# A vision block on one core: scaling split over two engines, scattering issued later, and implied waits of TensorE left out

## What was changed

Three edits. (1) The scaling of a normalised tile is divided: VectorE takes feature chunks 0 and 1, GpSimd chunks 2 and 3; each waits for the ring slot to be free and adds one to the semaphore, so its readers wait for twice the count. VectorE does its half directly behind the inverse deviation. (2) GpSimd issues the first scattering of a tile after it has added the squares of the coming tile instead of before. (3) In the routed tiles three waits of TensorE are left out (for all but the last tile, or for all), since waits that it has made earlier in its own order imply them.

```diff
+    BY_DVE = 2
...
-            engine.wait_ge(ln.out_done, t + 1 - READY)
+            engine.wait_ge(ln.out_done, 2 * (t + 1 - READY))
+
+    def home_free(engine, t):
+        if t >= RING:
+            gone = t - RING
+            engine.wait_ge(rows_turned, QT * (gone + 1))
+            engine.wait_ge(residual_done, gone + 1)
+            if gone in LATER:
+                n = LATER.index(gone)
+                engine.wait_ge(kept_out[n % 2], 16 * (n // 2 + 1))
+            else:
+                engine.wait_ge(gu_done, HC * (EARLY.index(gone) + 1))
...
-                    nc.gpsimd.tensor_tensor(normed[:, t % RING, :, 0:w], ln.centred[:, :, 0:w],
-                                            ln.inv[:, 0:w].unsqueeze(1).to_broadcast([P, KC, w]),
+                    nc.gpsimd.tensor_tensor(normed[:, t % RING, BY_DVE:KC, 0:w], ln.centred[:, BY_DVE:KC, 0:w],
+                                            ln.inv[:, 0:w].unsqueeze(1).to_broadcast([P, KC - BY_DVE, w]),
                                             ALU.mult).then_inc(ln.out_done, 1)
...
                     add_normed(t + 1)
-                    scatter(t, 0, P)
                     if coming:
                         ln.pool_sum_squares(pool, t + 2 - READY, width(t + 2))
+                    scatter(t, 0, P)
                     scatter(t, 1, P)
...
                         first = held[i] * HIDDEN
-                        pe.wait_ge(rows_t_done, i + 1)
-                        if i >= 2:
-                            pe.wait_ge(hid_done_b, i - 1)
+                        if i + 1 == ROUTED_TILES:
+                            pe.wait_ge(rows_t_done, i + 1)
...
-                        pe.wait_ge(hid_t_done, i + 1)
+                        if i + 1 == ROUTED_TILES:
+                            pe.wait_ge(hid_t_done, i + 1)
...
+                def scale(t):
+                    dve.wait_ge(ln.inv_done, t + 1 - READY)
+                    home_free(dve, t)
+                    w = width(t)
+                    nc.vector.tensor_tensor(normed[:, t % RING, 0:BY_DVE, 0:w], ln.centred[:, 0:BY_DVE, 0:w],
+                                            ln.inv[:, 0:w].unsqueeze(1).to_broadcast([P, BY_DVE, w]),
+                                            ALU.mult).then_inc(ln.out_done, 1)
...
                         ln.dve_inv(dve, t + 2 - READY, width(t + 2))
+                        scale(t + 2)
```

More of the change, by code:

```diff
@@ L1529, in _ @@
                 for n, t in enumerate(LATER):
-                    sp.wait_ge(ln.out_done, t + 1 - READY)
+                    sp.wait_ge(ln.out_done, 2 * (t + 1 - READY))
                     sp.dma_start(kept[n, :, :, 0:width(t)],
@@ L1573, in scale @@
                     pool.wait_ge(ln.inv_done, t + 1 - READY)
[L1574 to L1581, removed]
+                    home_free(pool, t)
                     w = width(t)
-                    nc.gpsimd.tensor_tensor(normed[:, t % RING, :, 0:w], ln.centred[:, :, 0:w],
-                                            ln.inv[:, 0:w].unsqueeze(1).to_broadcast([P, KC, w]),
+                    nc.gpsimd.tensor_tensor(normed[:, t % RING, BY_DVE:KC, 0:w], ln.centred[:, BY_DVE:KC, 0:w],
+                                            ln.inv[:, 0:w].unsqueeze(1).to_broadcast([P, KC - BY_DVE, w]),
                                             ALU.mult).then_inc(ln.out_done, 1)
```

## What the kernel has to compute

```python
flat = x.reshape(-1, Hs)                       # x: layer-normed tokens
g = flat @ shared_gate.T
u = flat @ shared_up.T
shared_out = jax.nn.sigmoid(g) * u @ shared_down.T
weights = jax.nn.softmax(flat @ router_w.T, axis=-1)
top_w, top_idx = jax.lax.top_k(weights, TOPK)
...
ge = jnp.einsum('nh,eih->nei', xb, wg)         # xb, wg, wu, wd in bfloat16
ue = jnp.einsum('nh,eih->nei', xb, wu)
he = jax.nn.sigmoid(ge) * ue
de = jnp.einsum('nei,ehi->neh', he, wd)
routed = (comb[:, :, None] * de).sum(axis=1)
return x + shared_out + routed
```

## Where the time went without the edit

| | |
|---|---|
| time of three runs, us | 1507.34, 1510.52, 1512.65 |
| time of the profiled execution, us | 1506.87 |
| its span, us | 1504.7 |
| granted TensorE clock, mean | 0.976 |
| TensorE matmul busy | 1352.4 us (90%) |
| VectorE busy | 843.4 us (56%) |
| ScalarE busy | 711.4 us (47%) |
| GpSimd busy | 549.0 us (36%) |

### Its profile

One profiled execution on the slowest core, in us unless ns is written; L12 is line 12 of the kernel. 1 busy time (PEld: TensorE's weight loads), 2 busy tenths in 40 slices (PEclk: granted clock), 3 DMA queues, 4 the chain that ended last, 5 costly groups with the idle time before them and its releaser, 6 DMA issues. The chain is left out here.

```text
span 1504.7 us, 28825 instructions
## 1 busy us (share of the span) xinstructions
PE 1352.4 (90%) x9933; PEld 1100.4 (73%) x9957; DVE 843.4 (56%) x2168; ACT 711.4 (47%) x1540; POOL 549.0 (36%) x525
## 2 busy tenths in 40 slices
PE   0789898999999999999999978499999989999998
PEld 0788667888888888888888856367677655555675
DVE  7999635555555555555555444355555454555454
ACT  4466535555555555455555434356556424444100
POOL 3888511111111101111111118467776412222675
PEclk9999998999999999999999979799999999999999
DMA  8000299200000000000000108510111133332464
GB/s 233 2 1 1 84 386 385 97 0 0 0 0 0 0 0 0 0 0 0 0 0 0 40 1 189 114 46 29 42 44 45 40 128 106 104 105 93 136 215 146
DMA packets 71692, 105.75 MB, mean 70 GB/s; under 512 B 7824, under 2 KB 56144, under 8 KB 71360
## 3 DMA queue, kind: packets, MB, share of 16 engines
q1 hardware_dynamic: 57872, 69.80, 13.9%
q0 software_dynamic: 13744, 34.94, 8.3%
HBM read 48.79 MB, written 64.59 MB: 75 GB/s over the span
## 5 line engine op out<-in xcount | busy, mean ns | idle before, releaser
L565 POOL TENSOR_TENSOR ln_out<-ln_centred,ln_inv 128x1024 f32<-128x1024 f32 x16 | 38.0, 2374 | 355.9 <-PE bank L841 333.6
L1029 ACT COPY prob_t<-turned 128x512 f32<-128x512 f32 x128 | 75.2, 587 | 186.5 <-PE turned L750 186.5
L822 PE MATMUL bank<-qkv_input_hi,qk_weights_hi 128*128 128x256 f32 x512 | 156.1, 305 | 0.0
L458 PE MATMUL s4d_acc<-mix,prod_re 128*128 128x128 f32 (+1 forms) x512 | 100.8, 279 | 55.9 <-DVE mix L422 44.9
L822 PE MATMUL bank<-qkv_input_lo,qk_weights_hi 128*128 128x256 f32 x512 | 145.0, 283 | 0.0
L822 PE MATMUL bank<-qkv_input_hi,qk_weights_lo 128*128 128x256 f32 x512 | 144.9, 283 | 0.0
L458 PEld LDWEIGHTS s4d_acc<-mix,prod_re 128*128 128x128 f32 x512 | 78.8, 194 | 57.8 <-issue 44.8
L1022 ACT ACTIVATE prob<-scores,neg_max 128x257 f32<-128x257 f32 x256 | 119.5, 478 | 2.5 <-DVE neg_max L1140 2.5
L495 POOL TENSOR_TENSOR ln_pair<-ln_square 128x512 f32<-128x512 f32 (+1 forms) x33 | 42.5, 1287 | 211.0 <-ACT ln_square L517 210.8
L822 PEld LDWEIGHTS bank<-qkv_input_hi,qk_weights_hi 128*128 128x128 f32 x512 | 97.8, 191 | 3.7 <-issue 3.7
L1140 DVE TENSOR_REDUCE neg_max<-scores 128x2 f32<-128x514 f32 x128 | 82.9, 687 | 30.6 <-PE scores L740 29.6
(11 more groups left out here) (314 smaller groups left out, 3729.6 us busy)
## 6 DMA issues: line engine op xcount, KB each, us to landing
expert_rows_by_region<-zeros SPq DMA_DIRECT2D x34, 1024.0 KB, 10.7
expert_rows<-expert_rows_by_region SPq DMA_DIRECT2D x72, 128.0 KB, 2.0
expert_out_by_tile<-expert_out POOLq DMA_DIRECT2D x72, 128.0 KB, 2.0
out<-store SPq DMA_DIRECT2D x32, 256.0 KB, 2.6
coef<-in_x SPq DMA_DIRECT2D x4, 1024.0 KB, 15.7
gate<-in_gate POOLq DMA_DIRECT2D x4, 704.0 KB, 10.7
up<-in_up POOLq DMA_DIRECT2D x4, 704.0 KB, 22.7
kept_normed<-normed_ring SPq DMA_DIRECT2D x5, 512.0 KB, 2.6
```

The source lines that it names most:

```text
L458: nc.tensor.matmul(out, prod_re[:, half, k].rearrange("p a b -> p (a b)"), moving, start=True, stop=False)
L822: ins = nc.tensor.matmul(proj[:, query, :], ws[:, which, k, cols], xs[:, k, :], start=(k == 0 and n == 0), stop=(k == KC - 1 and n == 2))
L1029: nc.scalar.copy(prob_t[:, u % 2], turned[:]).then_inc(turn_stored, 1)
```

## On the chip

The changed kernel takes 1490.54 us (median of 4 runs, 1486.13 to 1493.70) against 1509.79 us of the kernel before (4 runs beside it, 1507.34 to 1512.65).

What follows compares the result with a forecast made beforehand. The prediction took TensorE to bound both changed stages, so only its waits counted. From 1510.5 us it took 6.5 us for the first expert stage and 1.5 us for the routed tiles, giving 1502.5 us, range 1494 to 1509.

Steps and rivals of the forecast that it cites:

- The direction: Whole kernel: faster by over 0.3% with chance 0.70, within 0.3% 0.23, slower 0.07.
- the term of the routed tiles: Routed tiles: the removed waits were already implied, so little is gained; 1.5 us credited over 72 tiles.
- the one gap of a tile: Routed tiles: TensorE's only gap is 0.33 us ahead of the turned hidden rows, behind a register load that stays.
- The first expert stage, 6.5 us forecast: Layer norm's second matmul: GpSimd's sum starts about 0.95 us sooner in 1.60 us waits; 6.5 us over the stage.
- The expected follow-up: First expert stage: the routing mask comes sooner by as much as GpSimd's add, so the gain is not lost there.
- The halved scaling, credited with nothing: First expert stage: scaling is off TensorE's path, GpSimd standing idle 2.90 us before its 2.35 us scaling; no gain credited.
- the microsecond forecast: First expert stage: GpSimd's half of the scaling frees GpSimd about a microsecond earlier.
- The other side, about 1516 us if the halves shut each other out: First expert stage: halves exclude each other, delaying mask or hidden products 0.5 us in each of 15 tiles; about 1516 us.

## Afterwards

### Why the prediction was wrong: the routed tiles

The forecast was 1502.5 us, with 6.5 us gained in the first expert stage and 1.5 us in the routed tiles; the kernel took 1490.54 us. The direction was right, the first stage was right in its mechanism and gained 4.2 us, and the term of the routed tiles was about nine times too small. **The main cause of the gain is the waits left out of the routed tiles**: with those waits alone put back the kernel took 1503.83 us, 0.9952 of before instead of 0.987, and the routed stage 184.75 us instead of 169.92.

**The routed tiles, 1.5 us forecast, 13.2 us measured: the step that failed.** The argument was that the waits were already met, and that the one gap of a tile, ahead of turning the hidden rows, stood behind a register load that stays. The waits were met, and that gap was the largest; the conclusion was false. A wait that is met still has to be issued, and the waits came to two instructions of their own per tile. The page counts 139 instructions more with the waits back, and the tile takes 2.53 us instead of 2.31. Either of the two extra instructions alone costs 0.11 to 0.13 us per tile, and so does the one made by three met waits put at quite other places of the tile. So the price goes by instruction and hardly by place, and a good part of it comes due not where the instruction stands but in the gap behind the register load. The gap is where the lag of the whole tile comes out: with one wait instruction more ahead of turning the expert rows, 0.79 us passed between the product with up and turning the hidden rows instead of 0.67 us.

The lag exists because a tile of TensorE's stream holds a register load and 11 instructions that work out addresses, one for each of the 11 matmuls with gate, up and down. With these taken out (every tile then uses one expert's weights) and all three waits left in, the tile took 2.24 us and the gap was gone (0.60 us from up to turning, the product's own length). So the waits are free where TensorE's issue has lead, and cost 0.11 to 0.13 us an instruction where it has none.

The starts of the sequencer's instructions in the traces show how the price comes about. In a steady tile of the kernel before there are 18: three of the register load, 11 for addresses and four waits; in the changed kernel there are 16. From one start to the next it is, in the median, 0.65 us for the three of the load together, 0.11 to 0.12 us for one that works out an address and 0.11 to 0.13 us for a wait, in every kernel that has these instructions. One turn of them takes as long as the tile, so an instruction more lengthens the tile by its own step: 0.11 us for each of the two waits that went. Of the changed kernel's tile of 2.31 us the load takes 0.65 us and the addresses 1.32 us, so both use up the lead. By an estimate from these steps, leaving out either one alone would bring the turn below the 2.24 us of the tile without both; neither was run alone.

The Trainium skill, "Perfetto Trace Analysis", in its sections "Sequencer Loop" and "Per-engine timelines", describes how instructions for an engine are put into a queue in which they wait for their semaphores, while one that only the sequencer executes holds the sequencer through its wait. The trace agrees: without register instructions the sequencer came to the wait ahead of turning the expert rows 1.35 us before the first of these matmuls started, so its steps were hidden; in the changed kernel it was 0.41 us, and in the gap behind the register load that lead was used up.

**A second sign was overlooked.** The forecast looked for idle time in front of the weight loads. In the kernel before, the product with down started 0.24 us behind the turning of the hidden rows, against 0.17 us without the wait between them. Turning the expert rows, four such matmuls instead of three, takes 0.22 us to the next step. So the starts of the steps showed a second loss of some 0.07 us already, right at one of the waits.

**The first expert stage, 6.5 us forecast, 4.2 us measured: right in its mechanism, too large by what other tiles took back.** GpSimd was to add the squares of the coming tile before it issues a scattering, so that TensorE waits less for the sum. TensorE's waits for GpSimd's sum of squares fell from 17.0 to 10.4 us over the whole stage, 6.6 us. The expected follow-up also held: the routing mask, TensorE's next wait, came sooner along with the sum, because VectorE's comparison ends 0.15 us behind GpSimd's add in either kernel. With the scaling put back to GpSimd alone, these waits and the length of the stage stayed (304.15 us), so the later scattering issues did it.

In the trace the stage is shorter by 4.2 us only: over the whole stage TensorE's waits for the mask grew from 24.9 to 27.3 us. The first tiles gave their part back. There VectorE waits for scattered rows to land while the routed experts' weights are being loaded (before, the last of these loads landed 39.8 us after its issue between 913 and 916 us). VectorE's wait before:

```profile
955.82 0.69 DVE L1994 CAST token_rows<-turned_rows 128x512 bf16<-128x512 f32 x1 [18.69 <-DMA expert_rows_by_region<-token_rows,picked]
```

and after:

```profile
957.76 0.69 DVE L2007 CAST token_rows<-turned_rows 128x512 bf16<-128x512 f32 x1 [19.22 <-DMA expert_rows_by_region<-token_rows,picked]
```

Counted from the first matmul of the stage (905.42 and 907.30 us) the wait ends at 50.40 and 50.46 us: the same moment. What was saved ahead of it turned into a longer wait of TensorE (18.30 instead of 16.70 us).

**The halved scaling, credited with nothing: right.** With it undone the kernel took 1490.06 us, and the first expert stage 304.15 instead of 303.98 us. The scaling is off TensorE's path, since before the change GpSimd stood idle 36.4 us in all ahead of the 13 scalings between 980 and 1190 us, waiting for the deviation. The halving also freed GpSimd by 0.6 us a tile (2.35 to 1.77 us) instead of the microsecond forecast.

**The other side, about 1516 us if the halves shut each other out: the exclusion is seen, the price is not.** The 1516 us were not worked out in full: 15 times 0.5 us on top of 1502.5 us is 1510 us, and 1516 us also drops the gain of the first stage. TensorE waits for the mask 0.44 us a tile instead of 0.42, and for hidden products in this stage 0.2 us in all, before and after.

### What to carry to other kernels

Count what an engine has to issue, not only what it waits for: in a stream of short tensor instructions whose addresses come from registers, a wait that is long met still cost a tenth of a microsecond per turn of the loop here, and the time appeared as idle time with the releaser "issue" at another place of the loop. To tell, compare the distance between the starts of consecutive steps with the length of the step before, compare the instruction counts of two versions, and add up the steps of the engine's sequencer over one turn. When work is moved so that it no longer stands in front of a sum that TensorE waits for, look for a fixed later event, such as rows that land behind a weight load, that takes back the gain of the tiles ahead of it.

### What the runs showed of the hardware

A met wait of TensorE cost no time where no register work stood in the tile, and 0.11 to 0.13 us per tile for each extra instruction where it did; three waits at once made one such instruction in one place, and two waits or one made one in another. In these traces an instruction of TensorE carries at most one wait besides its work, and a wait that finds no room stands as an instruction of its own, which carries up to two (512 with one and 79 with two in the kernel before).

VectorE and GpSimd held each other up in the operations seen here that read two operands from the on-chip buffer. The two halves of the scaling, in the timeline of the changed kernel:

```profile
1103.04 0.69 DVE L1935 TENSOR_TENSOR normed_ring<-ln_centred,ln_inv 128x512 f32<-128x512 f32 x1
1103.09 1.77 POOL L1588 TENSOR_TENSOR normed_ring<-ln_centred,ln_inv 128x512 f32<-128x512 f32 x1 [0.17 <-DVE ln_inv L560]
```

GpSimd's half took 1.77 us, three quarters of the 2.35 us of the whole rather than half: from the end of VectorE's half (1103.73) to its own end (1104.86) are 1.13 us, about half of 2.35, as if it only started there. VectorE's comparison of the router shows the other direction, 1.24 us beside GpSimd's add and 0.29 us at 959 us, where GpSimd was idle. The Trainium skill, "Trainium Architecture — The Big Picture", "What this means for kernel authors", says that the ports of these two engines are the only contended pair on the engines' side of that buffer, and that the contention is an exclusive lock rather than a division of bandwidth; these rows agree.
